# Attention units of a transformer kernel: both products for the maxima at the head, side work between the two pairs of scores, four score banks and three maxima banks

**Profiler page.** The page is one execution under the profiler, slowest core; times in us unless marked ns, Lnnn a source line. Parts: engine busy times, 40 slices in busy tenths (PEclk is TensorE's granted clock), DMA queues, the critical chain, the costliest instruction groups (busy, mean ns, idle before and its releaser), DMA issues. The chain is left out here.

```text
span 1880.3 us, 28526 instructions
## 1 busy us (share of the span) xinstructions
PE 1600.6 (85%) x10136; PEld 774.3 (41%) x10136; DVE 1169.6 (62%) x2536; ACT 1037.3 (55%) x1950; POOL 461.6 (25%) x771
## 2 busy tenths in 40 slices
PE   6797486888878995888878999999999688887898
PEld 1444132222324662232324566666666223332465
DVE  5577635766775746766775765445544676676565
ACT  1311014777675573777675555545556477767453
POOL 2111404334542024334532000000003234453200
PEclk9999996999999997999999999999999799999999
DMA  8300012110101102110102101011001111010000
GB/s 202 83 1 2 1 46 62 39 32 13 34 3 47 36 10 81 39 32 15 33 12 75 36 1 63 1 63 35 1 1 39 51 39 34 16 30 23 7 26 26
DMA packets 44230, 65.37 MB, mean 35 GB/s; under 512 B 13020, under 2 KB 31820, under 8 KB 44090
## 3 DMA queue, kind: packets, MB, share of 16 engines
q1 hardware_dynamic: 39290, 60.69, 12.0%
q0 software_dynamic: 4800, 2.87, 0.6%
HBM read 39.56 MB, written 2.39 MB: 22 GB/s over the span
## 5 line engine op out<-in xcount | busy, mean ns | idle before, releaser
L1355 DVE TENSOR_REDUCE a_minus_max<-a_mx 128x2 f32<-128x1024 f32 x384 | 467.0, 1224 | 187.5 <-PE a_mx L1245 183.0
L1126 ACT ACTIVATE a_exp_scores<-a_st 128x512 f32<-128x512 f32 x768 | 417.2, 598 | 154.5 <-PE a_st L1262 142.8
L1945 DVE TENSOR_TENSOR m_hidden_parts<-m_hidden,m_hidden_parts 128x512 f16<-128x512 f32 x216 | 148.8, 690 | 295.6 <-ACT m_hidden L1758 295.4
L1758 ACT ACTIVATE m_hidden_parts<-m_hidden,mlp_b 128x512 f16<-128x512 f32 x216 | 148.2, 686 | 197.7 <-PE m_hidden L81 197.5
L1819 PE MATMUL m_out<-m_w_even,m_hidden_parts 128*128 128x288 f16 x1728 | 231.9, 286 | 0.0
L81 PE MATMUL m_hidden<-h_mlp_parts,w_parts 128*128 128x512 f16 x864 | 217.4, 389 | 8.3 <-PEq L855 8.3
L1262 PE MATMUL a_st<-q_stack,k_stack 55*128 55x512 f16 x768 | 153.3, 392 | 73.7 <-ACT a_exp_scores L1126 71.5
L1274 PE MATMUL a_av<-a_exp_scores,a_v_with_ones 128*32 128x512 f32 x1536 | 209.0, 618 | 2.5 <-ACT a_o_T L1133 2.5
L1245 PE MATMUL a_mx<-k_stack,q_stack 54*128 54x512 f16 x768 | 157.2, 404 | 51.6 <-DVE a_minus_max L1355 33.3
L1819 PEld LDWEIGHTS m_out<-m_w_even,m_hidden_parts 128*128 128x128 f16 x1728 | 168.8, 98 | 64.7 <-issue 0.6
L1262 PEld LDWEIGHTS a_st<-q_stack,k_stack 55*128 55x128 f16 x768 | 41.8, 93 | 294.4 <-ACT a_exp_scores L1126 196.8
(11 more groups left out here) (302 smaller groups left out, 2291.2 us busy)
## 6 DMA issues: line engine op xcount, KB each, us to landing
k_stack<-qk_parts SPq DMA_DIRECT2D x252, 36.0 KB
raw_weights<-in_w SPq DMA_DIRECT2D x6, 1152.0 KB, 5.7
q_stack<-qk_parts SPq DMA_DIRECT2D x108, 54.0 KB
ada_weights<-in_ada_w SPq DMA_DIRECT2D x2, 1944.0 KB, 15.9
raw_weights<-in_w SPq DMA_DIRECT2D x3, 1296.0 KB, 6.2
m_w_raw<-in_w SPq DMA_DIRECT2D x3, 1296.0 KB, 6.2
raw_weights<-in_qkv_w SPq DMA_DIRECT2D x3, 864.0 KB, 5.1
raw_weights<-in_w SPq DMA_DIRECT2D x18, 144.0 KB, 6.2
```

The lines of the kernel that those rows point to most:

```text
L1126: act.activation(E[:, U % 2, hd, :], st_slots[n % NST][:], ACT.Exp, scale=float(D) ** -0.5 / ROW_ONE).then_inc(s_str, 1)
L1355: dve.tensor_reduce(MX[:, (4 * b + p // 2) % 2, :].rearrange("p (i j) -> p i j", i=2)[:, :, at0:at0 + 1].squeeze(2), mx_slots[MM[key] % 2] ...
L1758: a = act.activation(to, hb[f % 3][:], ACT.Gelu_apprx_tanh, bias=b1[:, n, f:f + 1], scale=1.0 / WS)
L1945: dve.tensor_tensor(Hs[:, 1, f % 3, :], g32[:, F % 2, :], Hs[:, 0, f % 3, :], ALU.subtract).then_inc(s_hs, 1)
```

**Old kernel.**

| what | value |
|---|---|
| median of three runs | 1883.11 us |
| the profiled execution | 1881.99 us, span 1880.3 us |
| TensorE, VectorE, ScalarE, GpSimd busy | 85%, 62%, 55%, 25% of the span |
| first attention half, 318.9 to 577.0 us | TensorE 218.01, VectorE 179.85, ScalarE 186.32, GpSimd 102.80 us busy of 258.10 |
| granted TensorE clock there | 0.97 of full speed |
| TensorE waits for VectorE's maxima there, at the products | 4.3 us, 13 times |
| TensorE waits for ScalarE's exponentials there, at the scores | 23.7 us, 46 times |

**Reference program.**

```python
h = _modulate(_layernorm(x), shift_msa, scale_msa)
qkv = h @ W_qkv + b_qkv
qkv = qkv.reshape(b, l, 3, H, D)
q, k, v = (qkv[:, :, 0], qkv[:, :, 1], qkv[:, :, 2])
scores = jnp.einsum('blhd,bmhd->bhlm', q * scale, k)
attn = jax.nn.softmax(scores, axis=-1)
o = jnp.einsum('bhlm,bmhd->blhd', attn, v).reshape(b, l, c)
x = x + gate_msa * (o @ W_proj + b_proj)
```

**Change tried.** One generator, `unit`, now gives the order of a unit's work, and TensorE, VectorE and ScalarE all follow it. The first pair of products for the maxima comes ahead of the first pair of scores, and the second pair right behind it. All side work comes between the two pairs of scores, the weighted sum after the second. The score ring has four banks of 512. The maxima ring has three single banks; each product has a bank, a semaphore count and a reduce instruction of its own. For batches 1 to 3 ScalarE writes the q/k tile only as float32, and GpSimd makes the float16 copy from it ahead of its subtraction.

```diff
-NST = 3
+NST, NMX = 4, 3
...
+def unit(b, U):
+
+    nxt, done = b + 1 < B, b > 0
+    bm, pm = pair_of_unit(b, U)
+    if bm < B:
+        yield "mx", bm, pm, 2 * (U % 2)
+    yield "st", b, U, 0
+    if bm < B:
+        yield "mx", bm, pm, 2 * (U % 2) + 1
+    if U % 4 == 1 and (U > 1 or done):
+        yield ("oT", b, U // 4 - 1) if U > 1 else ("oT", b - 1, 3)
+    if U < 2:
+        yield "h", b + 1, U + 1
+    if nxt and U in (2, 3, 4, 5, 6):
+        yield "qk", b + 1, (2, 3, 4, 5, 6).index(U)
+    if nxt and U in (8, 10, 12, 14):
+        yield "v", b + 1, (8, 10, 12, 14).index(U)
+    if done and U in (7, 9, 11, 13):
+        yield "tok", b - 1, (7, 9, 11, 13).index(U)
+    if U % 4 == 2 and (U < 14 or nxt):
+        yield "maxT", b + U // 14, (U // 4 + 1) % 4
+    if done and U in (8, 10, 12, 14):
+        yield "chan", b - 1, (8, 10, 12, 14).index(U)
+    if done and U in (9, 11, 13, 15):
+        yield "proj", b - 1, (9, 11, 13, 15).index(U)
+    if b + 2 <= B and U == 15:
+        yield "h", b + 2, 0
+    yield "st", b, U, 1
+    if U > 0 or done:
+        yield ("av", b, U - 1) if U > 0 else ("av", b - 1, 15)
+    if b + 2 <= B and 3 <= U < 7:
+        yield "stats", b + 2, U - 3
+    if b + 2 <= B and U == 7:
+        yield "mean", b + 2
+
...
         st_slots = [ps(f"st{i}") for i in range(NST)]
-        mx_slots = [ps(f"mx{i}", (128, 1024)) for i in range(2)]
+        mx_slots = [ps(f"mx{i}") for i in range(NMX)]
         av = ps("av")
...
                 else:
+                    if r == NK:
+                        for i in range(NSTK):
+                            pool.wait_ge(s_stk[i], stacked(i, b - 1))
+                            if b == 1 and Q_DMAS[i]:
+                                pool.wait_ge(s_q0[i], 16 * Q_DMAS[i])
                     pool.wait_ge(s_str, ST["qk", b, r - NK] + 1)
+                    M = HD_ROWS[r - NK]
+                    done(pool.tensor_copy(PT[0:M, 0, r - NK, :], v32[0:M, (NLOW * b + r) % 3, :]))
                 if r == 2:
                     pool.wait_ge(s_lo[b], 2)
...
             def qk(b, c):
                 M, n = HD_ROWS[c], ST["qk", b, c]
-                if b > 0 and c == 0:
-                    for i in range(NSTK):
-                        act.wait_ge(s_stk[i], stacked(i, b - 1))
-                        if b == 1 and Q_DMAS[i]:
-                            act.wait_ge(s_q0[i], 16 * Q_DMAS[i])
                 taken(b, NK + c)
                 act.wait_ge(s_st, n + 1)
-                for to in (PT[0:M, 0, c, :], v32[0:M, (NLOW * b + NK + c) % 3, :]):
+                for to in (PT[0:M, 0, c, :],) * (b == 0) + (v32[0:M, (NLOW * b + NK + c) % 3, :],):
                     a = act.activation(to, st_slots[n % NST][0:M, :], ACT.Identity, bias=qkb[0:M, c:c + 1], scale=QK_SCALE / WS)
                 a.then_inc(s_str, 1)
 
...
             h_chunk(1, 0)
+            parts = {"oT": o_group, "h": h_chunk, "qk": qk, "chan": o_channels}
             for b in range(B):
                 for U in range(16):
-                    exps(b, U, (0, 1))
-                    if U % 4 == 1 and (U > 1 or b > 0):
-                        if U > 1:
-                            o_group(b, U // 4 - 1)
-                        else:
-                            o_group(b - 1, 3)
-                    if U < 2:
-                        h_chunk(b + 1, U + 1)
-                    if b + 1 < B and 2 <= U < 2 + NQK:
-                        qk(b + 1, U - 2)
-                    exps(b, U, (2, 3))
-                    if b > 0 and U in (8, 10, 12, 14):
-                        o_channels(b - 1, (U - 8) // 2)
-                    if b + 2 <= B and U == 15:
-                        h_chunk(b + 2, 0)
+                    for what in unit(b, U):
+                        if what[0] == "st":
+                            exps(b, U, (2 * what[3], 2 * what[3] + 1))
+                        elif what[0] in parts:
+                            parts[what[0]](*what[1:])
...
             def max_slot(key):
                 n = MM[key]
-                if n >= 2:
-                    pe.wait_ge(s_mmr, n - 1)
-                return mx_slots[n % 2]
+                if n >= NMX:
+                    pe.wait_ge(s_mmr, n - NMX + 1)
+                return mx_slots[n % NMX]
...
-                to = max_slot(("mx", b, p, t))
+                to = [max_slot(("mx", b, p, t, par)) for par in range(2)]
                 for par in range(2):
                     at0 = 64 * par
-                    mm = pe.matmul(to[:, par * 512:(par + 1) * 512], QS[at0:at0 + KS_ROWS, b % 2, p, t * 128:(t + 1) * 128],
-                                   KS[at0:at0 + KS_ROWS, b % 2, p, :], start=True, stop=True)
-                mm.then_inc(s_mm, 1)
+                    pe.matmul(to[par][:], QS[at0:at0 + KS_ROWS, b % 2, p, t * 128:(t + 1) * 128],
+                              KS[at0:at0 + KS_ROWS, b % 2, p, :], start=True, stop=True).then_inc(s_mm, 1)
...
             def take_max(b, p, t):
-                key = ("mx", b, p, t)
-                dve.wait_ge(s_mm, MM[key] + 1)
-                at0 = 4 * (p % 2) + t
-                dve.tensor_reduce(MX[:, (4 * b + p // 2) % 2, :].rearrange("p (i j) -> p i j", i=2)[:, :, at0:at0 + 1].squeeze(2),
-                                  mx_slots[MM[key] % 2][:].rearrange("p (i k) -> p i k", i=2), AX_X, ALU.max,
-                                  negate=True).then_inc(s_mmr, 1)
+                for par in range(2):
+                    n, at0 = MM["mx", b, p, t, par], 8 * par + 4 * (p % 2) + t
+                    dve.wait_ge(s_mm, n + 1)
+                    dve.tensor_reduce(MX[:, (4 * b + p // 2) % 2, at0:at0 + 1], mx_slots[n % NMX][:], AX_X, ALU.max,
+                                      negate=True).then_inc(s_mmr, 1)
 
             def maxima_row(b, g):
...
+            parts = {"st": scores, "mx": scores_for_max, "h": h_chunk, "qk": qk_tile, "v": v_tile, "tok": by_token,
+                     "maxT": transpose_maxima, "chan": by_channel, "proj": proj_tile, "av": weighted}
             for b in range(B):
-                nxt, done = b + 1 < B, b > 0
                 for U in range(16):
-                    bm, pm = pair_of_unit(b, U)
-                    more = bm < B
-                    scores(b, U, 0)
-                    if more:
-                        scores_for_max(bm, pm, 2 * (U % 2))
-                    if U < 2:
-                        h_chunk(b + 1, U + 1)
-                    if nxt and 2 <= U < 2 + NQK:
-                        qk_tile(b + 1, U - 2)
-                    if nxt and U in (8, 10, 12, 14):
-                        v_tile(b + 1, (U - 8) // 2)
-                    if done and U in (7, 9, 11, 13):
-                        by_token(b - 1, (U - 7) // 2)
-                    scores(b, U, 1)
-                    if more:
-                        scores_for_max(bm, pm, 2 * (U % 2) + 1)
-                    if U % 4 == 2 and (U < 14 or nxt):
-                        transpose_maxima(b + U // 14, (U // 4 + 1) % 4)
-                    if done and U in (8, 10, 12, 14):
-                        by_channel(b - 1, (U - 8) // 2)
-                    if done and U in (9, 11, 13, 15):
-                        proj_tile(b - 1, (U - 9) // 2)
-                    if U > 0:
-                        weighted(b, U - 1)
-                    elif b > 0:
-                        weighted(b - 1, 15)
-                    if b + 2 <= B and U == 15:
-                        h_chunk(b + 2, 0)
+                    for what in unit(b, U):
+                        if what[0] in parts:
+                            parts[what[0]](*what[1:])
             weighted(B - 1, 15)
             for what, t in LAST_TILES:
                 {"tok": by_token, "chan": by_channel, "proj": proj_tile}[what](B - 1, t)
...
+            parts = {"mx": take_max, "v": v_rows, "tok": o_rows, "maxT": maxima_row, "proj": branch, "mean": mean_var}
...
+                    for what in unit(b, U):
+                        if what[0] == "stats":
+                            stats(what[1], (what[2],))
+                        elif what[0] in parts:
+                            parts[what[0]](*what[1:])
+                    if b + 1 == B:
                         for k, low in WEIGHTS_AT.get(U, ()):
```

More of the change, by code:

```diff
@@ L731, in pair_of_unit @@
     return (b, p) if p < NP else (b + 1, p - NP)
+def unit(b, U):
[31 more added lines that the diff above has]
+        yield "mean", b + 2
 def lead_of(prepared):
-    firsts = [("mx", p, t) for p in range(2) for t in range(NT)] + [("maxT",)]
-    values, rest = [("v", t) for t in range(NT)], [("mx", p, t) for p in range(2, LEAD) for t in range(NT)]
+    firsts = [("mx", p, t, par) for p in range(2) for t in range(NT) for par in range(2)] + [("maxT",)]
+    values, rest = [("v", t) for t in range(NT)], [("mx", p, t, par) for p in range(2, LEAD) for t in range(NT) for par in range(2)]
     return firsts + values + rest if prepared else values + firsts + rest
@@ L744, in max_ring @@
```

(60 more changed lines are left out.)

**Predicted.** It took TensorE, busy 84% of the time in the attention units, as the limit, with a new 0.7 us stall on its path. Terms summed to +11 us per layer, +33 in all, for 1915 us, range 1893 to 1936.

**Outcome.** Change in run time: +2.2%.

The changed kernel takes 1924.69 us (median of four runs, 1921.01 to 1930.89), the kernel before 1882.4 us in the same comparison: a ratio of 1.0219, 95% interval 1.0168 to 1.027. It is slower by about 42 us. The profiled execution has a span of 1924.3 us, 44 us more than before, at a mean granted TensorE clock of 0.963, against 0.966 before.

The account below looks back on a forecast made before the run.

Parts of the forecast that it names:

- The score waits go: In the attention units, four score banks and side work between the scores remove most of TensorE's 71.5 us of waits for ScalarE.
- A read of 512 elements takes about 0.69 us: VectorE's read of one product's maxima bank, interpolated between 0.45 us for 288 elements and 1.224 us for 1024.
- The second products start 1.15 us after the first: In units with products, TensorE waits for VectorE's first read; one 0.22 us pair of scores stands between: 0.7 us stall.
- Units with a q/k tile: Attention units, 15 per layer: a stall of 0.46 us becomes one of 0.7, +0.2 us each, 3 us per layer.
- Units with a v tile: Attention units, 12 per layer: the v tile waits for a bank until 1.84 us; 4.00 us becomes 4.6, 7 us per layer.
- Token and projection units: Attention units, ten per layer: +0.3 us each, 3 us per layer.
- The lead: The 12 tiles ahead of a layer's first unit cost VectorE 0.15 us more each, 2 us per layer.
- Units with h tiles and the end of the last batch: These parts of each layer lose waits for ScalarE: -4 us per layer.
- GpSimd's casts are worth nothing: GpSimd's casts relieve ScalarE in units where it is not the limit, so nothing was counted for them.
- The way to the other side: Score-bank waits are the real limit, the maxima stall hides in TensorE's idle time: about 1840 us; faster by over 1%: 0.1.

**Why the prediction was right, and where its terms were off.**

The main cause. In the changed order a unit of attention begins with two pairs of products for the maxima, with only one pair of scores (0.22 us) between them, and three single banks have to hold the four products. So TensorE can't start the second pair before VectorE has reduced the first product. It stood idle 0.65 to 0.73 us for that in most units, with and without side work alike (0.41 to 0.52 in the first three units of later batches), and its waits for VectorE at the products went from 33.3 to 137.3 us. With a fourth maxima bank, taken from the scores and nothing else changed, those waits fell to 23.8 us and the kernel took 1853.94 us in place of 1924.69. With the second products moved behind the side work and the banks left alone it took 1838.15 us. Either edit alone ends the loss of 42 us, so what the kernel pays for is the pairing of that order with three banks, not either one: those banks in the old order took 1872.3 us, somewhat less than the 1882.4 of the kernel before.

The semaphores behind this wait keep TensorE from writing a bank that VectorE has still to read. The Trainium skill, "PSUM — Partial Sum Buffer", section "PSUM bank collisions raise a hardware error", has such a guard as a rule: "Semaphore-guard PSUM by bank × quadrant". No run here took the guard away.

Point by point, what the prediction said and what the runs showed:

- *The score waits go.* It said that four score banks and side work between the scores remove most of TensorE's 71.5 us of waits for ScalarE there. Right: TensorE's idle time at the scores fell from 73.7 to 4.2 us, and the largest sum of waits left there, behind ScalarE's h and q/k parts, is 2.5 us.
- *A read of 512 elements takes about 0.69 us*, interpolated between 0.45 us for 288 and 1.224 for 1024. Right: 0.686 on average. The Trainium skill, "VectorE: DVE Perf Modes", section "The TRN2 errata — SBUF-src ops pay a fixed extra latency per instruction", gives (N + 151) / 0.96 ns for a float32 tensor_tensor; by it 512 elements take an estimated 691 ns and 1024 take 1224. The trace agrees for the reductions, with 686 and 1224.
- *The second products start 1.15 us after the first.* It was 1.26 us in a q/k unit and 1.33 in the first unit with v and channel tiles, where VectorE started only 0.50 us after the products. In the q/k unit VectorE started 0.42 us after them as forecast; what was sized too short is the release, which came 0.15 us after the recorded end of a 0.69 us reduction, where the trace of before had 0.06 behind one of 1.22 us. By these figures the extra 0.09 us in each of a layer's 58 units with products is worth an estimated 16 us at most over the three layers.
- *Units with a q/k tile: +0.2 us, 3 us per layer.* Measured +0.33 on average and 4.9 us. Too low by 1.9: fourteen of the fifteen grew by 0.25 us on average, 3.5 us together, and the first of each layer by 1.4 alone. That one ran partly at a granted clock of 0.5, for which the prediction had no term.
- *Units with a v tile: +0.6 us, 7 us per layer.* Measured +0.64 without and +0.55 with channel transposes, 7.0 us in all, and the v tile started 1.84 us after the unit's first products, the number forecast. The exact total has luck in it: the one unit from which the term was worked out was to go from 4.00 to 4.6 us and went to 4.40, while others grew by more (3.63 to 4.33).
- *Token and projection units: +0.3 us, 3 us per layer.* Measured 1.9 us.
- *The lead, the 12 tiles of products ahead of a layer's first unit: +2 us per layer.* This term was mis-sized: 3.9, 4.6 and 3.8 us. It counted only 0.15 us per tile for the split reduction. In the lead the two reductions of a tile came every 1.46 us in place of 1.14, since VectorE also waited 0.17 us each time for a product that TensorE could start only when a bank came free. The split alone, with two double banks, made it 1.21, so most of the 0.32 us per tile is the three single banks. These stretches ran at a granted clock of 0.50; where it was 1.00, a tile of the changed kernel took 1.25 us.
- *Units with h tiles and the end of the last batch: -4 us per layer.* Measured -2.3 and -0.9.
- *GpSimd's casts are worth nothing.* Right: with the casts back on ScalarE the kernel took 1921.19 us.

The sum was +11 us per layer, 33 in all, for 1915 us: +9 for the units and +2 for the lead. The units brought +10.8 per layer and the lead 12 us over the three layers, together the 44 us by which the profiled spans differ. So the mechanism was right and the size short by a quarter, since the q/k units and the lead cost more than forecast and the h units gained less; the token units cost 1.1 us per layer less, which took as much off the error. The measured 1924.69 us lies inside the range of 1893 to 1936.

The way to the other side, that the score waits are the limit and the new stall hides in time in which TensorE would be idle anyway, for 1840 us, did not come about for the kernel: the waits at the scores went, and the wait at the products that took their place was longer. In units without side work the stall did hide, as the four of batch 0 took 3.06 us in place of 3.01. The gain from the score waits was real, though, once the stall was covered. With the second products behind the side work the kernel took 1838.15 us.

The split of the reduction is the part that could be taken for the cause, as VectorE's busy time rose by 29 us (1169.6 to 1199.0). Put alone on the kernel before, it made 1895.85 us, some 12 us more. With the fourth maxima bank VectorE did the same 768 reductions, and the kernel took 1853.94 us. VectorE was idle for 201.0 us waiting for products in the changed kernel, so the sum of its work wasn't what bound the units; the length of one read is a part of the wait.

**What to carry to other kernels.**

Follow a ring of buffers through one period in the order in which the producing engine writes it: when a period writes more tiles than the ring has buffers, the last of them waits for a read that can only begin in that same period, and whatever the producer does from the first write on must be as long as the read with its latencies (here 1.26 us from the first pair of products to the second, of which the first pair and the scores filled 0.61). Then either one more buffer or another place for the independent work mends it. The bank had to come from the scores here and brought back 36.4 us of waits there; moving the work cost nothing and gave the faster kernel, so the order is the first thing to try. Removing an engine's largest wait says little until the chain that is left has been priced, since one wait of 0.46 us in a unit with a q/k tile was traded for another of 0.65.

**What the runs showed of the hardware that was not expected.**

- Reductions on VectorE that follow one another with no wait overlap a little: four of 512 elements, of 0.686 us each on average, took 2.54 us together (0.635 each), and eight of 1024 in the kernel before's lead took 9.13 us (1.14 each, 1.224 alone).
- The time from the recorded end of a reduction to the start of the matmul that it released came in two sizes, and the length of the reduction doesn't decide which. The pairs of products of the changed kernel, which have waits for two banks ahead of them, started 0.15 us after a reduction of 512 elements (202 of 204 times). Its v tiles and most of its token tiles, with one wait ahead, started 0.06 us after the same kind of reduction (57 times). In the kernel before, with one wait for a bank per pair, it was 0.06 us behind 1024 elements (63 of 65), and with only the reduction split 0.06 behind 512. The longer time goes with the second wait for a bank, but no run changed that alone, so the cause stays open.
